# A graph-attention network with MLP and experts on one core: middle and last stage staggered by a batch, q/k/v bias moved to VectorE

## What was changed

"mid" and "last" get functions of their own, `staggered(kind)`, for each engine. A second buffer `h_c` is added, and batches use `h_b` and `h_c` in turn; the loop body holds two batches (`pairs`). In "last" the aggregation, turn and projection of batch it+1 stand on PE between the up and the down product of batch it; in "mid" its aggregation is made by VectorE during the up product, and its turn and projection stand after the down product, between the MLP of batch it and its q/k/v. The norm of the projection of batch it+1 is applied by VectorE inside the q/k/v steps of batch it ("mid"), or before the evictions of the down product ("last"). SP issues the write of h right after the MLP, and the loads of v and h of batch it+1 together at the start of batch it. In "mid" PE no longer multiplies the bias row in; the bias is loaded to all 125 partitions and VectorE adds it while it takes q, k and v out of PSUM, which ACT did before.

The diff, cut to its core (`hold` waits and counts; `o.turn0`, `o.turn1`, `o.turn2` count the turns of the next batch's aggregates, of the MLP's input and of the q/k/v input):

```diff
-        row_qkv = part(3 * D, 1)
+        row_qkv = part(3 * D, TN)
...
+        h_c = part(BT * D, TN).rearrange("p (j c) -> p j c", j=BT)
+        h_of = (h_b, h_c)
...
+        def pairs(eng, one):
+            with eng.Fori(0, NBATCH // 2) as i:
+                one(i * 2, False, 0)
+                one(i * 2 + 1, False, 1)
+            one(NBATCH - 1, True, 0)
...
-                                 (row_qkv[:, i * D:(i + 1) * D], A[f"L0_gnn_b{n}"][nl:nl + 1, :])]
+                                 (row_qkv[:, i * D:(i + 1) * D], A[f"L0_gnn_b{n}"][nl:nl + 1, :].to_broadcast([TN, D]))]
...
+                # SyncE
+                def batch(it, last, p):
+                    if not last:
+                        hold(sp, s["tok"], o.turn1(it) + 1, S["sp_passed"])
+                        load_vh(it + 1)
+                        if kind == "last":
+                            hold(sp, s["stat"], o.norm1(it) * BT + BT, S["sp_passed"])
+                            load_x(it + 1)
+                    hold(sp, s["done"], it + 1, S["sp_passed"])
+                    sp.dma_start(rows(h_dram, it), h_of[p]).then_inc(S["h_out"], 16)
+                    if kind == "mid":
+                        for j in range(BT):
+                            hold(sp, s["kvc"], it * BT + j + 1, S["sp_passed"])
+                            sp.dma_start(kv_out...[:, bass.ds(it * BT + j, 1), :], kv_b[:, j:j + 1, :]).then_inc(S["kv_out"], 16)
+                        hold(sp, s["q_done"], it + 1, S["sp_passed"])
+                        sp.dma_start(rows(q_tab[0:N, :], it), qf).then_inc(S["q_out"], 16)
+                    hold(sp, S["h_out"], it * 16 + (no * NBATCH + 1) * 16, s["out_free"])
+                    if kind == "mid":
+                        hold(sp, S["q_out"], it * 16 + (no * NBATCH + 1) * 16, S["sp_passed"])
+                        q_tiles(it * 4, 4)
...
+                # GpSimd
+                def batch(it, last, p):
+                    if not last:
+                        hold(pool, s["tok"], o.turn1(it) + 1, S["pool_passed"])
+                        homes(it + 1)
+                    if kind == "last" and not last:
+                        root(o.norm1(it))
+                    root(o.norm2(it, last))
+                    if kind == "mid" and not last:
+                        root(o.norm1(it))
...
+                # TensorE
+                def batch(it, last, p):
+                    turn(o.turn1(it))
+                    pe.wait_ge(s["evac"], o.turn1(it) + BT)
+                    for n in range(n_mlp):
...
+                    if kind == "last" and not last:
+                        pe.wait_ge(s["gelu"], it * n_mlp + n_mlp - 2)
+                        turn(o.turn0(it))
+                        project(o.turn0(it), o.free_proj(it))
+                    pe.wait_ge(s["gelu"], it * n_mlp + n_mlp)
+                    for j in range(BT):
+                        pe.wait_ge(s["bank_free"], o.free_mlp(it, last) + FREE[j])
+                        for f in range(FFN // P):
+                            mm = ten.matmul(bank[4 + j % 3][0:TN, 0:D], up_T[:, f, j * TN:(j + 1) * TN], w_down[:, f, :], ...)
+                    if kind == "mid":
+                        if not last:
+                            turn(o.turn0(it))
+                            project(o.turn0(it), o.free_proj(it))
+                        turn(o.turn2(it, last))
+                        for j in range(BT):
...
+                                for a in range(2):
+                                    mm = ten.matmul(b[0:TN, 0:c1 - c0], tok_T[:, a, j * TN:(j + 1) * TN], w_qkv[:, a, c0:c1], start=(a == 0), stop=(a == 1))
...
+                # VectorE
+                def projected(b, at, used, h, st):
+                    v.wait_ge(s["head"], b * H_STEPS[kind] + H_STEPS[kind])
+                    v.wait_ge(s["out_free"], b + 1)
+                    evict(at, used, h, h_n[kind], st)
+                    aggregate()
...
+                def batch(it, last, p):
+                    h, g = h_of[p], h_of[1 - p]
+                    st.did(bias(h, bias_down)); st.sync(v)
...
+                    if not last:
+                        v.wait_ge(s["evac"], o.turn1(it) + BT)
+                        head(it + 1)
+                        if kind == "last":
+                            projected(it + 1, o.proj(it), o.free_proj(it), g, st)
+                            rooted(o.norm1(it))
+                            v.wait_ge(s["evac"], o.turn0(it) + BT)
+                            for j in range(BT):
+                                scaled(tok, g, j).then_inc(s["tok"], 1)
+                    evict(o.mlp(it, last), o.free_mlp(it, last), h, h, st)
+                    v.sem_inc(s["done"], 1)
...
+                    aggregate()
+                    rooted(o.norm2(it, last))
+                    for j in range(BT):
+                        scaled(tok, h, j).then_inc(s["tok"], 1)
+                    if not last:
+                        projected(it + 1, o.proj(it), o.free_proj(it), g, st)
+                    for j in range(BT):
+                        v.wait_ge(s["mm"], o.turn2(it, last) + j + 1)
+                        st.did(tt(qf[:, j, 0:D], b0[:, 0:D], row_qkv[:, 0:D], ALU.add))
+                        st.did(tt(kv_b[:, j, 0:D], b0[:, D:2 * D], row_qkv[:, D:2 * D], ALU.add))
+                        tt(kv_b[:, j, D:ROW] (h d -> d h), b1[:, 0:D], row_qkv[:, 2 * D:3 * D], ALU.add).then_inc(s["kvc"], 1)
+                        st.did(tt(qr[:, j, 0:D], qf[:, j, 0:D], kv_b[:, j, 0:D], ALU.mult))
+                        if not last and j < 3:
+                            for i in range(2 * j, min(2 * j + 2, BT)):
+                                scaled(tok, g, i).then_inc(s["tok"], 1)
+                        st.did(vec.tensor_reduce(qf[:, j, D:QC], ...))
+                    v.sem_inc(s["q_done"], 1)
```

More of the change, by code:

```diff
@@ L100, in count, with __init__, turn1, turn0 @@
     return sum(s in names for s in PASSES[kind])
+class Staggered:
+    def __init__(self, kind):
+        self.mid = kind == "mid"
+        self.per = (3 if self.mid else 2) * BT
+    def turn1(self, it):
+        return it * self.per + BT
+    def turn0(self, it):
+        return it * self.per + 2 * BT
+    def turn2(self, it, last):
+        return it * self.per + (2 if last else 3) * BT
+    def proj(self, it):
+        return it * self.per + (2 if self.mid else 1) * BT
+    def mlp(self, it, last):
+        return it * self.per + (1 if self.mid or last else 2) * BT
+    def free_proj(self, it):
+        return it * (2 * BT) + (2 if self.mid else 1) * BT
+    def free_mlp(self, it, last):
+        return it * (2 * BT) + (1 if self.mid or last else 2) * BT
+    def norm1(self, it):
+        return it * 2 + (2 if self.mid else 1)
+    def norm2(self, it, last):
+        return it * 2 + (1 if self.mid or last else 2)
 R_MEAN, R_E1, R_E2, R_E3, R_TOPW, R_WEIGHTS = 1, 4, 17, 38, 41, 46
@@ L105 @@
 H_STEPS = {"in": 5, "mid": 6, "last": 6, "moe": 1}
-D_STEPS = {"in": 15, "mid": 21, "last": 17, "moe": 21}
+D_STEPS = {"in": 15, "mid": 31, "last": 17, "moe": 21}
 PREP_LESS, PREP_CNT, PREP_SPREAD, PREP_QUAD, PREP_ROWS, PREP_FULL = 6, 28, 32, 35, 94, 140
@@ L505, in _ @@
             firsts(1)
-            dense("last")
+            staggered("last")
             sp.wait_ge(S["pass_over"], 3)
@@ L890, in _ @@
             mm.then_inc(S["route_pe"], 1)
-            ten.matmul(bank[7][0:TN, :], ones[0:1, 0:TN], row_qkv[:, D:3 * D], start=True, stop=True).then_inc(S["route_pe"], 1)
+            ten.matmul(bank[7][0:TN, :], ones[0:1, 0:TN], row_qkv[0:1, D:3 * D], start=True, stop=True).then_inc(S["route_pe"], 1)
             pe.wait_ge(S["route"], R_TOPW)
@@ L931, in dense, with staggered, turned @@
                 batches(act, kind, batch)
+            def staggered(kind):
+                s, o = PS[kind], Staggered(kind)
+                n_mlp = FFN // P * 2
+                def turned(at):
+                    for j in range(BT):
+                        act.wait_ge(s["turned"], at + j + 1)
+                        sca.activation(tok_T[:, :, j * TN:(j + 1) * TN], bank[j % 2][:, 0:2 * TN].rearrange("p (a n) -> p a n", a=2), ACT.Copy).then_inc(s["evac"], 1)
+                def batch(it, last, p):
+                    turned(o.turn1(it))
+                    for n in range(n_mlp):
+                        f, (c0, cn) = n // 2, MLP_CUT[n % 2]
+                        act.wait_ge(s["up"], it * n_mlp + n + 1)
+                        sca.activation(up_T[:, f, c0:c0 + cn], bank[n % 4][:, 0:cn], ACT.Gelu, bias=up_bias[:, f:f + 1]).then_inc(s["gelu"], 1)
+                    if not last:
+                        turned(o.turn0(it))
+                    if kind == "mid":
+                        turned(o.turn2(it, last))
+                turned(0)
+                pairs(act, batch)
             def edges(layer):
@@ L1567, in _ @@
             fold("mid")
-            dense("mid")
+            staggered("mid")
             edges(1)
```

(2 more changed lines are left out.)

190 lines of the change are left out of this document (176 added, 14 removed).

## What the kernel has to compute

```python
h = x @ w_in + b_in
for l in range(2):
    xn = layernorm(h)
    q, k, v = xn @ wq[l] + bq[l], xn @ wk[l] + bk[l], xn @ wv[l] + bv[l]
    agg = softmax over the edges into a node of (q[dst] . k[src]), applied to v[src]
    h = h + agg @ wo[l] + bo[l]
    h = h + gelu(layernorm(h) @ w1[l] + b1[l]) @ w2[l] + b2[l]
```

## The kernel as it stood

| | us |
|---|---|
| median of three runs | 4554.28 |
| lowest, highest | 4543.77, 4559.70 |
| profiled execution, its own time | 4563.15 |
| its span in the trace | 4561.4 |

### Its profile

The page is one execution under the profiler, slowest core; times in us unless marked ns, Lnnn a source line. Parts: engine busy times, 40 slices in busy tenths (PEclk is TensorE's granted clock), DMA queues, the critical chain, the costliest instruction groups (busy, mean ns, idle before and its releaser), DMA issues.

```text
span 4561.4 us, 39690 instructions
## 1 busy us (share of the span) xinstructions
PE 2560.5 (56%) x7877; PEld 1596.7 (35%) x7878; DVE 2459.9 (54%) x3890; ACT 1350.7 (30%) x3982; POOL 1831.8 (40%) x1938
## 2 busy tenths in 40 slices
PE   6743445444554445588873544455444445476788
PEld 3321223222332223354441322333222223354666
DVE  3654666666666667423213666666666666633223
ACT  1112333333333334222212333333333333222132
POOL 3016555555555554101006555555555555211000
PEclk7775666666666666688885666666666666687789
DMA  2235556555555655311116655555555555311011
GB/s 85 73 86 174 169 169 182 175 175 175 170 176 177 178 173 162 87 45 45 51 41 179 179 175 174 172 167 168 173 176 177 175 174 177 103 37 56 17 43 35
DMA packets 284726, 607.24 MB, mean 133 GB/s; under 512 B 51297, under 2 KB 162097, under 8 KB 284664
## 3 DMA queue, kind: packets, MB, share of 16 engines
q0 software_dynamic: 149904, 471.38, 35.5%
q1 hardware_dynamic: 134760, 135.14, 9.2%
HBM read 511.50 MB, written 94.78 MB: 133 GB/s over the span
## 4 chain that ended last, share of the span: by engine, by line
PE 28%; issue 24%; another core or an unknown queue 20%; DVE 13%; ACT 7%; DMA 4%; POOL 2%; SPq 1%; ACTq 0%; DVEq 0%; POOLq 0%
PE bank L728 6%; PE bank L735 6%; PE bank L779 4%; PE bank L766 3%; PE bank L746 3%; ACT hot_q L942 2%; DVE ring L1447 2%; DMA h_dram<-ring 2%; PE bank L744 2%; ACT hot_w L958 2%; DVE ring L1470 2%; DVE bank L1464 1%; ACT stage_o L967 1%; DVE ring L1461 1%
## 5 line engine op out<-in xcount | busy, mean ns | idle before, releaser
L593 POOL DMA_INDIRECT ring<-kv_table,stage_ix x1760 | 1669.0, 948 | 1406.4 <-PE bank L779 606.1
L1447 DVE TENSOR_TENSOR ring<-ring,bank 128x1024 f32<-128x1024 f32 x440 | 533.7, 1213 | 1003.2 <-issue 727.6
L779 PE MATMUL bank<-ring,hot_w 128*128 128x272 f32 x1760 | 682.0, 533 | 253.6 <-issue 153.3
L757 PE MATMUL bank<-pens,ident_b 8*128 (+1 forms) x440 | 109.4, 249 | 1172.5 <-ACT hot_q L942 709.6
L766 PE MATMUL bank<-qs,hot_q 128*128 x1760 | 707.0, 540 | 65.6 <-issue 33.8
L779 PEld LDWEIGHTS bank<-ring,hot_w 128*128 128x128 f32 x1760 | 422.0, 259 | 487.6 <-issue 227.7
L942 ACT ACTIVATE hot_q<-bank,row_of 128x128 f32<-128x128 f32 x880 | 274.8, 365 | 904.6 <-remote 567.8
L1452 DVE TENSOR_REDUCE s<-ring 128x32 f32<-128x1024 f32 x440 | 534.0, 1214 | 5.9
L757 PEld LDWEIGHTS bank<-pens,ident_b 8*128 8x128 bf16 x440 | 42.0, 96 | 1384.7 <-issue 1384.7
L766 PEld LDWEIGHTS bank<-qs,hot_q 128*128 128x128 f32 x1760 | 411.3, 256 | 182.6 <-issue 97.8
L570 POOL TENSOR_SCALAR rs<-mv 125x5 f32<-125x5 f32 x35 | 7.0, 199 | 1038.1 <-DVE mv L1307 1037.8
(11 more groups left out here) (272 smaller groups left out, 2489.5 us busy)
## 6 DMA issues: line engine op xcount, KB each, us to landing
agg_d<-stage_o SPq DMA_DIRECT2D x440, 136.0 KB
ring<-kv_table,stage_ix POOLq DMA_INDIRECT x1760
kv_table<-ring SPq DMA_DIRECT2D x50, 250.0 KB
h_dram<-ring SPq DMA_DIRECT2D x15, 625.0 KB
ring<-h_dram SPq DMA_DIRECT2D x15, 625.0 KB
q_tab<-ring SPq DMA_DIRECT2D x10, 644.5 KB
ring<-in_x_dram SPq DMA_DIRECT2D x10, 625.0 KB
ring<-kv_table SPq DMA_DIRECT2D x10, 625.0 KB
```

The lines of the kernel that those rows point to most:

```text
L593: gps.indirect_dma_start(out=chunk[:, par * G + i, j, :], out_offset=None, in_=table, in_offset=bass.IndirectOffsetOnAxis(ap=stage_ix[:, p ...
L779: mm = ten.matmul(b_acc[i % 2][:, lo - OWN:MC], hot_w[:, i % 4, :], chunk[:, s, j, lo:ROW], start=(j == 0), stop=(j == QD // 2 - 1), skip_ ...
L1447: tt(k_, k_, q, ALU.mult).then_inc(S["q_used"], 1)
```

## Timing with the edit

Faster: a run takes 3.8% less time than it did.

The changed kernel took 4381.17 us (median of 8 runs, 4379.49 to 4397.01) beside 4556.69 us for the kernel before, measured with it (8 runs): ratio 0.9619, interval 0.9599 to 0.9638. On a second chip the ratio was 0.9587 (0.9562 to 0.9613). The profiled execution took 4390.29 us, its span 4388.5: 172.9 less than the span before.

What follows compares the result with a forecast made beforehand. It took chains of waits in the middle and last stages, where no batch overlaps the next, as the bound. Middle 137 less, last 50 less, small things 1 more: 186 less, giving 4368 us for the median, range 4323 to 4420.

Steps and rivals of the forecast that it cites:

- likeliest case: Whole kernel: the forecast itself, 4368 us for the median, with 4345 to 4392 as its own range; chance 0.59.
- The hole in the middle: Middle cycle, inside the down product: PE waits 3.5 us for a bank, as VectorE's head waits for v and h.
- The clock after it: Middle cycle: 1.4 us added because PE's clock falls after such waits, making 66.6 into 68.
- The q/k/v step: Middle stage: without the bias products a tile takes PE 2.97 us, five tiles 14.9.
- VectorE's list: Middle q/k/v step: additions, product, sum and two norms take VectorE 2.9 us a tile, so PE stays the bound, barely.
- Down product to q/k/v: Middle stage: turn and projection of the next batch moved here take PE 10.4 us against 6.6 before.
- The last stage's two DMA terms: Last cycle, ahead of the next turn: write of h 11.9 us, then the loads of v and h 12.7.
- they run beside the write of h, as now: Last stage: POOL's gathers stand behind the root of the previous batch's last norm, so run beside the write of h.
- A: Middle and last cycles: loads come earlier than PE needs the head; cycles 63.1 and 45.4, total 4318 us; chance 0.13.
- B: Middle and last stages: clock falls to 1.2 GHz in each gap left; 65 us more, 4433; chance 0.17.
- C: Middle q/k/v step: VectorE becomes the bound, at 4.64 a tile nothing of the bias gained; 42 more, 4410; chance 0.07.
- D: Both stages: six waits for late loads eat everything; at 31 us more each nothing is left; slower, chance 0.02.

## Afterwards

### Why the prediction held, and which of its terms did not

The time fell inside the likeliest case's own range, 13 above the number. The mechanism was the one that was forecast: holes in three middle and three last cycles, each ended by VectorE's head, and that by the loads of v and h. The early loads show it as a cause: with only SP's order changed, the middle holes go and the last ones fall to 1.5 and less. The wait of VectorE for SP ahead of the projection's evictions, 37.0 before, is gone too. By its steps:

- **The hole in the middle was mis-sized**: 3.5 forecast, 8.13, 8.18 and 6.56 measured. Two terms of its sum were too small. The write of q was put at 8.7 "alone now"; it took 11.6, and it was not alone: at a mean of 103 GB/s these 11.6 us moved 1.2 MB, and q has 0.66, so transfers issued before it, k's and v's writes among them, were still moving. The loads were put at 15.1 and took 17.1. Splitting the writes alone took 7.2 from the first and 1.6 from the second, and the whole hole with it; splitting the loads took 7.0 from the second and left 1.6 to 2.9 of the hole.
- **The clock after it** was put at 1.4 and cost 2.4 to 3.0 in the two down tiles (9.4 to 10.0 for 7.0, the first 5 to 6 us of them at 0.50).
- **The q/k/v step was put too long**: 14.9 for 13.0. I took the two bias pieces off the tile by their own durations in rows 2, 1.67; the bias on PE again shows 2.05: the weight products of a tile take 2.97 beside bias products and 2.59 without them. Why is not shown. That this step came out shorter while the hole came out longer is luck, and so part of the miss does not show in the time.
- **VectorE's list** was put at 2.9 and took 2.67. The permuted addition, 0.61, lay between the bounds 0.42 and 0.89, nearer to the lower, and not at the 0.47 taken.
- Down product to q/k/v: 10.2 for 10.4. Batch 0: 23.3 for 25.3. Last batch: 59.4 for 59.3. End of q/k/v until q has landed: 12.0 for 11.2. Load list: 1.7 more for 1. So the cycles, 72.6, 72.2 and 71.1 for 68, carry the whole miss of the middle stage.
- **The last stage's two DMA terms were both off and nearly cancelled**: the write 8.1, 6.9 and 7.1 for 11.9, the loads 15.3 to 15.6 from the first issue for 12.7, and with SP's step between them 24.4, 23.2 and 22.9 for 24.6. The step that failed is "they run beside the write of h, as now": POOL's gathers now start behind the write and end beside the loads. With no load of q ahead of them the loads were longer, not shorter, than the 13.9 of rows 5 and 6, and the write did not keep the length of rows 3. That the gathers moved the time from one to the other fits these rows, but no run tested it apart. Holes 10.7, 9.4 and 9.2 for "some 10"; projection 6.1 to 5.4 for 6.7; cycles 57.0, 55.1 and 54.8 for 57. So close a result for this stage is in part luck.

The rivals. A's mechanism was right and its condition was not met: it forecast 4318, 50 less than the number, if the loads came in time, and the early loads gave 57 to 64 less than the changed kernel by the stages, whose hole in the middle was longer. B came in part, and cheaper than it was priced: the granted clock does fall to 0.50 in the holes, and in the 4.1 us gap ahead of the last middle batch's q/k/v step, but in the cycle shown it is back at 1.00 from 2111 on, 5 us after PE has begun again (2105.98; 5 to 6 in the other two), and costs 2 to 3 us in place of 11 (8 in the last stage). The up products of batches 1 to 4 are 17.10 at 1.00; only those of batch 0, with a norm gap ahead as before, are 18.49 at 0.92 and 19.91 at 0.86. C was close: in the first three tiles VectorE's list is as long as PE's (2.67 beside 2.59), though PE's waits show none for it. D's point, holes 31 longer, was far off.

Of the two prices that were weighed for the loads, the row's held. In the windows above, transfers of 125 rows ran at a share of 0.33 and 0.34; the load of 128 rows at 1.01, the write cut into 112 and 13 at 0.86. The Trainium skill ("DMA: Bandwidth & Descriptors", "Why a DMA increments its semaphore by 16 and not by 1") has a transfer run on the largest number of engines up to 16 that divides its slowest dimension; the trace agrees: that is 16 for 112 rows and 5 for 125, and 5 of 16 is 0.31. I used that to keep the slow loads, and did not ask what the same rule does to the writes ahead of them.

### What to carry to other kernels

When a stage is staggered, the next limit is whatever stands last in the queue that feeds the moved step, so write that queue out with every transfer's landing, not only its issue, and count what is still moving when a transfer starts. Before an order is rewritten for it, look at the share of DMA engines in a window: a tile of 125 rows that moves at a third of them can be cut into 112 and 13. Of two cures of one wait the second brought nothing here, so measure them apart. And when undoing a part costs what it was priced at, read the stage's pieces all the same: here four of them happened to add up to it.

### What the runs showed of the hardware

- One transfer cut in two pieces of 112 and 13 rows took 4.4 in place of 11.6 (write of q, with the writes of k and v cut too) and 8.9 in place of 15.9 (two loads); the mean rates of these stretches are 215 in place of 103 GB/s, and 205 in place of 114.
- VectorE's addition from PSUM took 0.42 into a plain tile and 0.61 into a permuted one.
- In the kernel before, PE worked through the q/k/v step with its bias products for 14.5 us (2059.80 to 2074.34) and 23.4 us (2248.92 to 2272.30) on end at a granted clock of 0.50. With the bias on VectorE the first products after the same gap took 7.31 at a mean of 0.73 (2026.57 to 2033.88).
- The edges of layer 1, with the same code in every kernel, took 1502 to 1546 us, and differed by up to 14 between four traces on one chip; a gain of 5 us can't be read from the ratio. The same kernel's stages differed by 6.3 and 0.7 between two traces.
